# Attention and FFN block: small VectorE copies moved to ScalarE and GpSimd, and one score product issued earlier

## The diff under test

ScalarE takes over the copy of the transposed maxima (`copy_mt`), and also copies the turned accumulator with its sums from PSUM to the new SBUF tile `sums` (`copy_sums`), both between exponentials 19 and 20 of a step. VectorE keeps only the reciprocal, which reads `sums` (`invert`). GpSimd multiplies, behind its splitting of the maxima (`normalize`). `sums` and `rden` have two buffers. Score 22 waits for ScalarE's copies in place of the division. The last step keeps the division on VectorE. In the third eighth of a step (tb == 2) TensorE issues score 10 ahead of the burst with V, the burst that waits for the saved accumulator, and not behind it.

```diff
--- before.py
+++ after.py
@@ -91,7 +91,8 @@
         mrest = sb("mrest", [P, PAIRS])
         mpc = sb("mpc", [P, 2, P], BF16)
         mrow = sb("mrow", [PIECES * PAIRS, 2, P], BF16)
-        rden = sb("rden", [P, TPC, HG])
+        rden = sb("rden", [P, 2, TPC, HG])
+        sums = sb("sums", [P, 2, TPC, HG, DH + 1])
         w1 = sb("w1", [P, 4])
 
         wraw = sb("wraw", [P, 3, DM])
@@ -212,7 +213,8 @@
         score_a, max_done = sem("score_a"), sem("max_done")
         split_step, mt_ready, mt_copied = sem("split_step"), sem("mt_ready"), sem("mt_copied")
         score_b, prob_done, pv_done = sem("score_b"), sem("prob_done"), sem("pv_done")
-        acc_saved, sel_ready, rden_done, sel_used = sem("acc_saved"), sem("sel_ready"), sem("rden_done"), sem("sel_used")
+        acc_saved, sel_ready, sel_copied = sem("acc_saved"), sem("sel_ready"), sem("sel_copied")
+        rden_done, sel_used = sem("rden_done"), sem("sel_used")
 
         f_in, fsum_done, fsum_all, fscale_step = sem("f_in"), sem("fsum_done"), sem("fsum_all"), sem("fscale_step")
         f_in2, tern_step = sem("f_in2"), sem("tern_step")
@@ -420,6 +422,14 @@
                 if ch > 1:
                     add_mem(ch)
 
+            def normalize(i, c):
+
+                q = 4 * i + c
+                pool.wait_ge(rden_done, q + 1)
+                pool.tensor_tensor(attn[:, i, c // 2, :, HG * DH * (c % 2):HG * DH * (c % 2 + 1)].rearrange("p t (h d) -> p t h d", h=HG),
+                                   sums[:, c % 2, :, :, 0:DH], rden[:, c % 2, :, :].unsqueeze(3).broadcast_to([P, TPC, HG, DH]),
+                                   ALU.mult).then_inc(sel_used, 1)
+
             def ternary(w, part):
 
                 if part == 0:
@@ -444,6 +454,8 @@
             def quad(i, c):
                 if exists(i, c, 1):
                     split_max(*at(i, c, 1))
+                if not is_first(i, c):
+                    normalize(*at(i, c, -1))
                 if i == 0:
                     if c == 0:
                         pool.wait_ge(fscale_step, 3)
@@ -488,6 +500,14 @@
                     if ch >= 2:
                         act.wait_ge(proj_ready, 4 * (ch - 1))
                     nc.scalar.activation(xT[:, kc, ch % 2, :], ps[:, x_bank(ch, kc), :], ACT.Copy).then_inc(xt_copied, 1)
+
+            def copy_mt(i, c, bank=MISC):
+
+                q = 4 * i + c
+                act.wait_ge(mt_ready, q + 1)
+                if q >= 2:
+                    act.wait_ge(mrow_in[(c - 2) % 4], 32 * ((q - 2) // 4 + 1))
+                nc.scalar.activation(mrow[:, c % 2, :], ps[0:PIECES * PAIRS, bank, 0:P // 2].bitcast(BF16), ACT.Copy).then_inc(mt_copied, 1)
 
             def sum_weight(w):
 
@@ -534,6 +554,8 @@
                     sum_weight(ch - 1)
                 if ch in (1, 2):
                     copy_x(ch + 1)
+                if ch == 2:
+                    copy_mt(0, 0, 2)
             act.dma_start(fraw_to(0), f_dram[0]).then_inc(f_in2, 16)
 
             def high_pieces(g):
@@ -560,6 +582,15 @@
                 if n >= 2:
                     act.wait_ge(hid_done, n - 1)
                 nc.scalar.activation(silu[n % 2][:, :], ps[:, n % 2, :], ACT.Tanh, scale=hscale[:, 5:6]).then_inc(silu_done, 1)
+
+            def copy_sums(i, c):
+
+                q = 4 * i + c
+                act.wait_ge(sel_ready, q + 1)
+                if q >= 2:
+                    act.wait_ge(sel_used, q - 1)
+                sel = ps[:, MISC, SEL0:SEL0 + TPC * SELW].rearrange("p (t h w) -> p t h w", t=TPC, w=VW // 2)[:, :, 0:2 * HG - 1:2, :]
+                nc.scalar.activation(sums[:, c % 2, :, :, :], sel[:, :, :, 0:DH + 1], ACT.Copy).then_inc(sel_copied, 1)
 
             def save_acc(i, c):
 
@@ -580,6 +611,11 @@
                         act.wait_ge(pv_done, times_v_done(q - 1, t + PSLOTS))
                     nc.scalar.activation(prob[:, t % PSLOTS, :], ps[:, 4 + slot_of(t) % 3, :], ACT.Exp,
                                          scale=SCALE).then_inc(prob_done, 1)
+                    if t == MISC_SLOT - 1:
+                        if exists(i, c, 1):
+                            copy_mt(*at(i, c, 1))
+                        if not first:
+                            copy_sums(*at(i, c, -1))
                     if t == 2 * HG - 1 and not first:
                         save_acc(*at(i, c, -1))
                     if is_last(i) and c == 2 and t == TILES - 1:
@@ -708,28 +744,24 @@
 
                 take_max(0, k // PAIRS, [k % PAIRS])
 
-            def copy_mt(i, c, bank=MISC):
+            def invert(i, c):
 
                 q = 4 * i + c
-                dve.wait_ge(mt_ready, q + 1)
-                if not (isinstance(i, int) and q < 2):
-                    if isinstance(i, int) and i == 0:
-                        dve.wait_ge(mrow_in[(c - 2) % 4], 32)
-                    elif c >= 2:
-                        dve.wait_ge(mrow_in[c - 2], 32 * (i + 1))
-                    else:
-                        dve.wait_ge(mrow_in[c + 2], 32 * i)
-                v.tensor_copy(mrow[:, c % 2, :], ps[0:PIECES * PAIRS, bank, 0:P // 2].bitcast(BF16)).then_inc(mt_copied, 1)
-
-            def normalize(i, c):
+                dve.wait_ge(sel_copied, q + 1)
+                if q >= 2:
+                    dve.wait_ge(sel_used, q - 1)
+                v.reciprocal(rden[:, c % 2, :, :], sums[:, c % 2, :, :, DH]).then_inc(rden_done, 1)
+
+            def normalize_last(i, c):
 
                 q = 4 * i + c
                 sel = ps[:, MISC, SEL0:SEL0 + TPC * SELW].rearrange("p (t h w) -> p t h w", t=TPC, w=VW // 2)[:, :, 0:2 * HG - 1:2, :]
                 dve.wait_ge(sel_ready, q + 1)
-                v.reciprocal(rden[:, :, :], sel[:, :, :, DH]).then_inc(rden_done, 1)
+                dve.wait_ge(sel_used, q)
+                v.reciprocal(rden[:, c % 2, :, :], sel[:, :, :, DH]).then_inc(rden_done, 1)
                 dve.wait_ge(rden_done, q + 1)
                 v.tensor_tensor(attn[:, i, c // 2, :, HG * DH * (c % 2):HG * DH * (c % 2 + 1)].rearrange("p t (h d) -> p t h d", h=HG),
-                                sel[:, :, :, 0:DH], rden[:, :, :].unsqueeze(3).broadcast_to([P, TPC, HG, DH]),
+                                sel[:, :, :, 0:DH], rden[:, c % 2, :, :].unsqueeze(3).broadcast_to([P, TPC, HG, DH]),
                                 ALU.mult).then_inc(sel_used, 1)
 
             def quad(i, c):
@@ -747,10 +779,8 @@
                     add_attention(1)
                     make_hidden(2)
                     attention_stats(1)
-                if exists(i, c, 1):
-                    copy_mt(*at(i, c, 1))
                 if not is_first(i, c):
-                    normalize(*at(i, c, -1))
+                    invert(*at(i, c, -1))
                 if exists(i, c, 2):
                     take_max(*at(i, c, 2), range(split, PAIRS // 2))
 
@@ -886,7 +916,6 @@
                 early_max(13 + st)
                 scale_mem(2, st)
             early_max(17)
-            copy_mt(0, 0, 2)
             early_max(18)
             for p, j in enumerate(JOBS):
                 take_rest(3, j)
@@ -918,7 +947,7 @@
             full = slice(0, TPC)
             low_pieces(1)
             make_hidden(7)
-            normalize(ITERS - 1, 3)
+            normalize_last(ITERS - 1, 3)
             for g in range(1, CHUNKS):
                 make_hidden(ER * g)
                 if g == 1:
@@ -1050,7 +1079,7 @@
                 if exists(i, c, 1):
                     pe.wait_ge(mt_copied, 4 * i + c + 2)
                 if not is_first(i, c):
-                    pe.wait_ge(sel_used, 4 * i + c)
+                    pe.wait_ge(sel_copied, 4 * i + c)
 
             def scores(i, c, t):
 
@@ -1123,8 +1152,11 @@
                     scores(i, c, HG * tb + 1)
                     if is_last(i) and c == 3 and tb:
                         up_gate(0, [tb - 1], (0,))
+                    if tb == 2:
+                        scores(i, c, HG * tb + 2)
                     burst(i, c, tb, 0)
-                    scores(i, c, HG * tb + 2)
+                    if tb != 2:
+                        scores(i, c, HG * tb + 2)
                     if exists(i, c, ahead):
                         max_scores(*at(i, c, ahead), [first + 1])
                     scores(i, c, HG * tb + 3)
```

## The program it belongs to

```python
scores = jnp.einsum('bsqhd,bthd->bqhst', qh, kh) * scale
probs = jax.nn.softmax(scores, axis=-1)
a_dot = jnp.einsum('bqhst,bthd->bsqhd', probs, vh)
...
out = a_dot * (1.0 - w) + a_mem * w
x = _layernorm(x + out)
x = _layernorm(x + ffn(x))      # silu(x @ Wu.T) * (x @ Wg.T) @ Wd.T, ternary weights
```

## Baseline

| | |
|---|---|
| median of 3 runs | 821.62 us (819.97 to 822.25) |
| profiled execution | 822.44 us, its span 820.6 us |
| busy, share of the span | PE 92%, DVE 88%, ACT 79%, POOL 18% |
| 200 to 640 us, busy of 440 us | PE 432.28, DVE 438.80, ACT 414.45, POOL 35.84 |
| granted TensorE clock, 200 to 640 us | 1.00 |

### Profiler output for the unedited kernel

The page is one execution under the profiler, slowest core; times in us unless marked ns, Lnnn a source line. Parts: engine busy times, 40 slices in busy tenths (PEclk is TensorE's granted clock), DMA queues, the critical chain, the costliest instruction groups (busy, mean ns, idle before and its releaser), DMA issues. The chain is left out here.

```text
span 820.6 us, 18188 instructions
## 1 busy us (share of the span) xinstructions
PE 757.2 (92%) x7116; PEld 252.7 (31%) x7116; DVE 720.8 (88%) x882; ACT 646.7 (79%) x1189; POOL 151.2 (18%) x222
## 2 busy tenths in 40 slices
PE   5646979999999999999999999999999999998996
PEld 3422532222222222222222222222222223345554
DVE  2457789999999999999999999999999999477556
ACT  2503259999999999999999999999999998874442
POOL 5311225363500000000000000000000001143444
PEclk9857659999999999999999999999999999999998
DMA  5331340202000000000000000000000000000001
GB/s 174 105 114 28 115 117 33 74 21 75 23 22 22 28 25 27 28 22 22 22 23 22 21 24 25 27 26 27 23 22 23 23 2 3 2 2 0 28 27 51
DMA packets 16893, 30.68 MB, mean 37 GB/s; under 512 B 4456, under 2 KB 12520, under 8 KB 16104
## 3 DMA queue, kind: packets, MB, share of 16 engines
q1 hardware_dynamic: 15688, 23.24, 8.6%
q10 hardware_dynamic: 1120, 6.29, 2.3%
HBM read 22.97 MB, written 5.77 MB: 35 GB/s over the span
## 5 line engine op out<-in xcount | busy, mean ns | idle before, releaser
L704 DVE TENSOR_REDUCE mx<-ps 128x1 f32<-128x1024 f32 x512 | 586.8, 1216 | 16.6 <-PE ps L1034 16.0
L581 ACT ACTIVATE prob<-ps 128x512 f32<-128x512 f32 x1024 | 556.4, 597 | 47.6 <-PE ps L1068 34.8
L1082 PE MATMUL ps<-prob,vop 128*32 128x256 f32 x4096 | 327.7, 392 | 9.9 <-ACT acc_sb L570 9.9
L1034 PE MATMUL ps<-kop,qop 48*128 48x512 f16 x1024 | 305.2, 392 | 13.6 <-DMA kop<-k_pieces 12.2
L1068 PE MATMUL ps<-qop,kop 51*128 51x512 bf16 x1024 | 310.5, 386 | 1.6 <-DVE attn L731 0.8
L1082 PEld LDWEIGHTS ps<-prob,vop 128*32 128x32 f32 x4096 | 81.1, 108 | 216.9 <-issue 108.5
L1068 PEld LDWEIGHTS ps<-qop,kop 51*128 51x128 f16 x1024 | 60.5, 94 | 214.0 <-ACT prob L581 180.6
L403 POOL TENSOR_TENSOR mpc<-mx,zeros 128x16 bf16<-128x16 f32 x32 | 7.1, 223 | 498.8 <-DVE mx L704 498.8
L1196 PE MATMUL ps<-qop,upT 128*128 128x512 f16 x256 | 59.5, 380 | 5.5 <-DVE rest L837 5.4
L1034 PEld LDWEIGHTS ps<-kop,qop 48*128 48x128 bf16 x1024 | 53.3, 94 | 25.4 <-issue 20.2
L442 POOL TENSOR_TENSOR prob<-rest,prob 128x512 f16<-128x512 f32 x24 | 28.1, 1180 | 35.4 <-ACT prob L553 35.4
(11 more groups left out here) (111 smaller groups left out, 431.7 us busy)
## 6 DMA issues: line engine op xcount, KB each, us to landing
qop<-q_pieces SPq DMA_DIRECT2D x64, 192.0 KB
q_pieces<-pcs SPq DMA_DIRECT2D x16, 192.0 KB, 3.3
fraw<-in_L_ffn_W_up ACTq DMA_DIRECT2D x2, 1024.0 KB, 8.0
xr<-in_L_attn_x SPq DMA_DIRECT2D x4, 512.0 KB, 7.5
fraw<-in_L_ffn_W_gate ACTq DMA_DIRECT2D x2, 1024.0 KB, 4.9
fraw<-in_L_ffn_W_down ACTq DMA_DIRECT2D x2, 1024.0 KB, 7.1
kop<-k_pieces SPq DMA_DIRECT2D x8, 192.0 KB
out<-kop SPq DMA_DIRECT2D x3, 512.0 KB, 3.0
```

Of the source, the lines that this page charges most:

```text
L581: nc.scalar.activation(prob[:, t % PSLOTS, :], ps[:, 4 + slot_of(t) % 3, :], ACT.Exp, scale=SCALE).then_inc(prob_done, 1)
L704: v.tensor_reduce(mx[:, c % 2, p:p + 1], ps[:, 2 * (p % 2):2 * (p % 2) + 2, :], AX.XY, ALU.max, negate=True).then_inc(max_done, 1)
L1034: last = pe.matmul(ps[:, 2 * (p % 2) + half, :], qop[rows, c, j, P * st:P * (st + 1)], kop[rows, b, HG * hg + j, :], start=True, stop=True)
L1082: last = pe.matmul(ps[VW * j:VW * (j + 1), ACC, cols], vop[:, b, key_tile(t), HG * hg + j, :], prob[:, t % PSLOTS, cols], start=(group == ...
```

## On the chip

The edit hardly moved the run time (+0.37%).

The changed kernel takes 823.52 us (median, 822.14 to 825.65) against 821.05 us before (817.96 to 822.25). The ratio is 1.0037, 95% interval 1.0024 to 1.0049: slower by about 2.5 us (0.4%; at least 0.2% by the interval), outside the predicted range of 814.0 to 821.5 us. The profiled execution spans 823.2 us (820.6 before).

The account below looks back on a forecast made before the run. VectorE was taken to fill the 18.8 us step; 0.4 us less work, some 0.2 us returned as a wait, and TensorE's 0.1 to 0.2 us left 0.14 over 31 steps, 4.4 us: 817.2 us, range 814.0 to 821.5.

Parts of the forecast that it names:

- A cost put at nothing: GpSimd's product, moved from VectorE: claimed off the path, nothing reading it until the much later add of the attention.
- the gain of 4.4 us: Whole kernel: 0.1 to 0.2 us left per attention step, taken as 0.14 over 31 steps.
- VectorE is what fills it: Attention step of 18.8 us: VectorE's 374 maxima hold it 427.3 us between 200 and 640 us, 0.4 us idle.
- The wait that the prediction had priced: VectorE's reciprocal in each step waits for ScalarE's second copy, giving back some 0.2 us of the 0.4 saved.
- The early third score product: Third product ahead of TensorE's burst uses its 0.33 us wait for the saved accumulator, may return 0.1 to 0.2 us.
- The prediction's strongest way to a slower kernel: ScalarE's copies with semaphore waits cost over 0.64 us, ScalarE bounds, each step grows 0.1 us, 825 us; slower: chance 0.10.

## Looking back

### Why the prediction was wrong

The prediction was 817.2 us, faster; the kernel takes 823.52 us against 821.05, ratio 1.0037 (1.0024 to 1.0049). Two steps of it failed. A cost put at nothing made the kernel slower; and the gain of 4.4 us did not come, so that even without that cost it stood at 820.80 us.

**Main cause: GpSimd's order in the last step.** The prediction called GpSimd's product "off the path: nothing reads it until the add of the attention much later". True of its readers, and the failed step all the same: the question was what stands behind it on its engine. In the last of the 32 steps GpSimd, which runs its instructions in program order, sat 24.52 us in front of the product (it waits for VectorE's reciprocal, which waits for ScalarE's copy), while two low pieces of the hidden FFN rows, begun at 711.06 and 714.78 us before the change, waited behind it until 718.68 us. The first of them reads the buffer that VectorE's hidden row 3 writes, so VectorE stood 1.74 us. The stretch between the last two reciprocals grew from 17.59 to 20.79 us. With those low pieces moved ahead of the product in the changed kernel, the stretch was 17.66 us and the kernel took 820.80 us, ratio 0.9992 (0.9976 to 1.0008). With only a wait for the reciprocal put ahead of them in the kernel before, it was 20.44 us and the kernel took 823.40 us, ratio 1.0031 (1.0013 to 1.0049). Both directions agree, so this cause is shown. The Trainium skill, "PSUM — Partial Sum Buffer", section "Engine vs sequencer instructions", says that the queues of ScalarE, VectorE and GpSimd are strictly first in, first out; the trace agrees (24.52 us of idle time in front of one product, two ready pieces behind it).

**The expected gain: VectorE did not set the pace.** The prediction read "VectorE is what fills it" from 0.4 us of idle time in 440, and gave the step 0.1 to 0.2 us back for 0.4 us less work on VectorE, less a wait for ScalarE's second copy. With the maxima taken over 896 of 1024 scores, 2 us less work per step, the step went from 18.83 to 18.79 us only. With TensorE's products for the maxima cut by an eighth it went to 18.72 us, and with the change beneath it to 18.60. TensorE paced the steps at 18.8 us, VectorE needed about 18.72 us: 0.1 us apart. TensorE's own rows add up to it: of the 16 bursts with V of a step, 14 begin 1.11 us after the one before, one 1.5 us at the saved accumulator and one 1.7 us with the turning. The change gave 0.03 us per step where 0.14 was forecast, and of that only 0.02 us in the regular step (18.81 to 18.79 us). With the third score back behind the burst, so that only the moved copies are left, a step took 18.82 us: VectorE's lighter load gave the regular step nothing and turned into a wait of 0.25 us for TensorE. The wait that the prediction had priced, for ScalarE's copy, does not show in the steps.

**The early third score product.** It was to return 0.1 to 0.2 us of TensorE's 0.33 us wait. It ran inside that wait, but the burst still starts when the accumulator is saved, 0.94 us after the first score of its eighth, as before, and the eighth of the step takes 2.62 us in both traces (401.00 to 403.62, 401.14 to 403.76). From that burst to the next it is 1.11 us with three products between them (401.94 to 403.05) as with four (402.08 to 403.19); likely, though only argued, because two row halves run side by side. With the score back behind the burst the ratio was 1.0038 against 1.0037, and a step took 18.82 us against 18.80.

**ScalarE's copies.** Right: they were put at about 0.31 us each and took 0.26 and 0.28 us, inside the gap of 0.64 us, and ScalarE did not become the bound. The prediction's strongest way to a slower kernel (825 us) was just that ScalarE would; its time came close by luck, from the wrong engine.

### What to carry to other kernels

Before moving an operation to an idle engine, list what stands behind it in that engine's order in every stage, the last above all; a wait carried along with it holds up all of that, though nobody reads the result. With three engines within 1% of each other, an engine without idle time is not yet the one that sets the pace: a small cut to each engine's work, one at a time, tells, and the largest gain to be had is the distance to the next engine (here 0.1 us of 18.8). Idle time that a change frees and the trace shows as a new wait hints at the engine that paces, but does not prove it: the same wait, 5.9 us in 440, stood there when TensorE had been given less work.

### What the runs showed of the hardware

A VectorE instruction's busy time overlaps the next: maxima of 1.216 us started about 1.13 us apart when VectorE was full (16 in 18.18 us with TensorE's products narrowed), and narrower ones of 1.09 us at 1.11 us under TensorE's pace. A row of the timeline without gaps, and 0.4 us of idle time in 440, can thus hide slack of some 0.1 us per step.

VectorE's tensor_scalar on 128x256 float32 in SBUF, from 700 to 760 us of the changed kernel, against the kernel before (durations min/median/max):

```profile
L828 DVE TENSOR_SCALAR xr<-xr,mv,rstd x12: 400/408/1323, 722.0 to 756.1; 128x256 f32<-128x256 f32 x12
```

```profile
L798 DVE TENSOR_SCALAR xr<-xr,mv,rstd x12: 401/408/675, 720.5 to 753.6; 128x256 f32<-128x256 f32 x12
```

The long ones, 1.10 to 1.32 us, fall while GpSimd has its float32 subtraction of 1.16 us in hand, and each ends about 0.15 us after it; GpSimd's took 1.15 to 1.20 us there. Four of them took 3.05 us from 721.98 us (two long, two short), beside GpSimd's two from 721.91, and 1.38 us before, when GpSimd was idle. The Trainium skill, "SBUF — State Buffer", section "Who interferes with whom", says that a tensor_scalar in a two-port mode contends with GpSimd for one pair of ports and that the later of the two blocks for a whole instruction. The blocking agrees with the durations; that these tensor_scalars run in such a mode no trace shows. It was no cause of the loss by itself: with GpSimd's order mended the four still took 3.06 us. VectorE's scalar_tensor_tensor with two float32 inputs of 128x256 in SBUF (L838 of the changed kernel) stretched too, and there GpSimd with it: four took 2.57 us from 726.27 us beside a GpSimd subtraction of 1.46 us, against 1.66 us from 711.10 with GpSimd idle.

GpSimd's product of 128x128 float32 took 407 ns from SBUF (mean of 31 in the changed kernel), VectorE's 292 ns from PSUM (mean of 32 before).
